# W_O turned by VectorE in the head, x of group 0 loaded third, the weight product behind the first y products

**Profile.** The page is one execution under the profiler, slowest core; times in us unless marked ns, Lnnn a source line. Parts: engine busy times, 40 slices in busy tenths (PEclk is TensorE's granted clock), DMA queues, the critical chain, the costliest instruction groups (busy, mean ns, idle before and its releaser), DMA issues.

```text
span 592.6 us, 8992 instructions
## 1 busy us (share of the span) xinstructions
PE 569.6 (96%) x2826; PEld 476.8 (80%) x2826; DVE 434.8 (73%) x993; ACT 344.7 (58%) x677; POOL 171.5 (29%) x180
## 2 busy tenths in 40 slices
PE   8999999999999999999999999999999999999923
PEld 7888788888888888888888888888888888888812
DVE  4734678787787778687787778687787779688573
ACT  4644445656664755657665655657565655657434
POOL 1121415060421515060421516060431505060111
PEclk9999999999999999999999999999999999999976
DMA  8870607426172736426172736427172736402111
GB/s 285 169 117 1 72 0 72 142 38 128 51 136 77 96 116 69 144 39 127 47 131 81 92 121 71 142 36 125 51 126 87 88 124 67 146 1 88 56 71 71
DMA packets 152247, 54.79 MB, mean 92 GB/s; under 512 B 133797, under 2 KB 133797, under 8 KB 152229
## 3 DMA queue, kind: packets, MB, share of 16 engines
q1 hardware_dynamic: 152064, 54.54, 44.0%
q10 hardware_dynamic: 164, 0.03, 0.0%
HBM read 37.78 MB, written 16.78 MB: 92 GB/s over the span
## 4 chain that ended last, share of the span: by engine, by line
PE 95%; DVE 2%; POOL 1%; ACT 1%; issue 0%; POOLq 0%; DVEq 0%
PE ring L910 66%; PE p_banks L821 11%; PE o_bank L821 8%; PE ring L843 3%; PE turn_bank L940 2%; PE turn_bank L821 2%; PE turn_bank L954 1%; POOL xt_pair L337 1%; PE p_banks L849 1%; ACT x_res L480 1%; DVE x_res L746 0%; POOL rstd L376 0%; POOL p_mix L356 0%; PE p_banks L815 0%; POOL rstd L363 0%
## 5 line engine op out<-in xcount | busy, mean ns | idle before, releaser
L356 POOL TENSOR_TENSOR p_mix<-p_sb,p_far 64x256 f32<-64x256 f32 x64 | 46.9, 732 | 279.2 <-ACT p_far L467 276.7
L910 PE MATMUL ring<-xt_hi,tri_hi 128*128 128x512 f32 x320 | 126.1, 394 | 1.3 <-POOL xt_pair L337 1.3
L910 PE MATMUL ring<-xt_hi,tri_lo 128*128 128x512 f32 x320 | 124.8, 390 | 0.0
L910 PE MATMUL ring<-xt_pair,tri_hi 128*128 128x512 f32 x320 | 124.6, 389 | 0.0
L555 DVE TENSOR_TENSOR y_both<-ring,y_both 128x512 fp32r<-128x512 f32 x128 | 87.1, 690 | 42.0 <-ACT y_both L390 35.7
L337 POOL TENSOR_TENSOR xt_pair<-xt_raw,xt_hi 128x512 fp32r<-128x512 f32 x64 | 88.8, 1398 | 60.8 <-ACT xt_hi L426 58.7
L910 PE MATMUL ring<-wvo_hi,xt_hi 128*128 128x512 f32 x256 | 102.8, 402 | 0.0
L910 PE MATMUL ring<-wvo_hi,xt_pair 128*128 128x512 f32 x256 | 100.4, 392 | 0.0
L910 PE MATMUL ring<-wvo_lo,xt_hi 128*128 128x512 f32 x256 | 100.3, 392 | 0.0
L390 ACT CAST y_both<-ring 128x512 fp32r<-128x512 f32 x128 | 73.2, 583 | 38.0 <-PE ring L910 37.6
L390 ACT CAST u_hi<-ring 128x512 fp32r<-128x512 f32 x64 | 37.4, 584 | 84.1 <-PE ring L910 84.1
(11 more groups left out here) (148 smaller groups left out, 804.1 us busy)
## 6 DMA issues: line engine op xcount, KB each, us to landing
x_in<-in_x_dram SPq DMA_DIRECT2D x64, 256.0 KB, 5.7
x_res<-in_x_dram SPq DMA_DIRECT2D x16, 1024.0 KB, 5.3
out_dram<-x_res SPq DMA_DIRECT2D x64, 256.0 KB, 2.0
x_res<-in_L_gnn_W_lang_dram SPq DMA_DIRECT2D x4, 256.0 KB, 3.6
x_in<-in_L_gnn_W_O_dram SPq DMA_DIRECT2D x4, 256.0 KB, 5.4
x_res<-in_L_gnn_W_grav_dram SPq DMA_DIRECT2D x4, 256.0 KB, 5.9
xt_raw<-in_L_gnn_W_V_dram SPq DMA_DIRECT2D x4, 256.0 KB, 6.7
mask<-in_adj_dram ACTq DMA_DIRECT2D x2, 16.0 KB, 5.7
```

The source lines that it names most:

```text
L356: nc.gpsimd.tensor_tensor(p_mix[rows, pair], p_sb[rows, pair, :, :, h, :], p_far[rows, pair], ALU.add).then_inc(mix_ready, 1)
L910: done = nc.tensor.matmul(dst[:], lhs_t, rhs, start=m == 0, stop=m == len(terms) - 1)
```

**Old kernel.**

| what | value |
|---|---|
| median of 3 runs | 594.7 us (594.21 to 594.96) |
| profiled execution, its own time | 594.38 us |
| span of the profiled execution | 592.6 us |
| TensorE busy with matmuls | 569.6 us, 96% of the span |
| VectorE, ScalarE, GpSimd busy | 434.8, 344.7, 171.5 us |
| chain that ended last | 95% TensorE, 2% VectorE, 1% GpSimd, 1% ScalarE |
| one 128x512 hi eviction of y on ScalarE | 583 ns |
| one 128x512 lo eviction of y on VectorE | 690 ns |
| waits of TensorE in the first 90 us | 1.5 us at the start, 1.3 us ahead of y of group 1 |

**Task.**

```
x: (128, 64, 512) f32, adj: (64, 64); W_*: (512, 512)
z_l, z_g, v = x W_lang^T, x W_grav^T, x W_V^T
A_l = relu(zn zn^T) off the diagonal, zn = z_l / |z_l|
A_g = exp(-d2 / 2 sigma^2) off the diagonal, d2 from z_g z_g^T
K   = w_l rownorm(A_l * adj) + (1 - w_l) rownorm(A_g * adj)
out = layernorm(x + (K v) W_O^T)
```

**Patch.** W_O is loaded as 32x32 blocks into the buffer of the grav weight, turned by VectorE like x, and split from SBUF; its TensorE transposes are gone. The load order becomes lang, grav, x of group 0, W_V, W_O. W_V goes to the buffer of the lang weight. The weight product stands behind the y products of group 0 and ahead of its inner products and of the first u fill, in the two `p_bank`s, `turn_bank` and `o_bank`. ScalarE and VectorE take x of group 0 ahead of the lang triangle, and rows of the grav triangle in turn with chunks of W_V. The first four y fills wait for the lang triangle's banks, the lang y for the whole lang triangle, and the third fill for the whole grav triangle.

```diff
 SyncE
-            for k, w in (("lang", w_lang), ("o", w_o), ("grav", w_grav), ("v", w_v)):
+            load_weight("lang", w_lang)
+            load_weight("grav", w_grav)
...
-            sp.wait_ge(ring_ready, W_O_AT + C)
             load_squares(0)
-            for g, name in ((0, "lang"), (1, "grav")):
-                sp.wait_ge(w_hi[name], C)
-                sp.wait_ge(w_lo[name], C)
-                load_residual(g)
+            sp.wait_ge(w_hi["lang"], C)
+            sp.wait_ge(w_lo["lang"], C)
+            load_weight("v", w_v)
+            sp.wait_ge(w_hi["grav"], C)
+            sp.wait_ge(w_lo["grav"], C)
+            for q in range(QUADS):
+                sp.dma_start(x_res[1][q * SQ:(q + 1) * SQ].rearrange("s c (j r) -> s c j r", r=SQ),
+                             w_o_sq[q]).then_inc(wo_loaded, DMA)
             sp.wait_ge(xt_turned, C)
             load_squares(1)
+            sp.wait_ge(w_hi["v"], C)
+            sp.wait_ge(w_lo["v"], C)
+            load_residual(0)
+            sp.wait_ge(wo_turned, C)
+            load_residual(1)
 ScalarE, head
             weight_hi("grav")
+            for c in range(C):
+                transposed_hi(0, 0, c)
             act.wait_ge(scalars_spread, 1)
             (two Exp)
             for r in range(C):
                 triangle_hi(LANG, r)
-            stage_hi(W_O_AT, wo_t_hi)
-            weight_hi("v")
             for r in range(C):
                 triangle_hi(GRAV, r)
-            for c in range(C):
-                transposed_hi(0, 0, c)
-            stage_hi(W_VO_AT, wvo_hi)
+                weight_hi("v", (r,))
 ScalarE, group 0
                 take_hi("y", LANG, 3)
+                if first:
+                    turned_wo_hi(0)
+                    turned_wo_hi(1)
                 take_hi("y", LANG, 0)
                 take_hi("y", GRAV, 0)
+                if first:
+                    turned_wo_hi(2)
+                    turned_wo_hi(3)
...
-                take_hi("u", 0)
-                copy_p(0)
+                if first:
+                    for r in range(C):
+                        hi_of_bank(wvo_hi[:, r, :], vo_banks[r][:], W_VO_AT + r + 1)
+                    copy_p(0)
+                    take_hi("u", 0)
 VectorE, head (in group 0 it follows ScalarE's order with the lo parts)
             weight_lo("grav")
+            for c in range(C):
+                turn_squares(0, c)
             for r in range(C):
                 triangle_lo(LANG, r)
-            stage_lo(W_O_AT, wo_t_hi, wo_t_lo)
-            weight_lo("v")
             (gates)
             for r in range(C):
                 triangle_lo(GRAV, r)
-            for c in range(C):
-                turn_squares(0, c)
-            stage_lo(W_VO_AT, wvo_hi, wvo_lo)
+                weight_lo("v", (r,))
+            for c in range(C):
+                turn_wo(c)
 TensorE
-            pe.wait_ge(ident_ready, 1)
-            for c in range(C):
-                pe.wait_ge(w_loaded["o"][c], DMA)
-            for c in range(C):
-                if c == C - 1:
-                    pe.wait_ge(exps_ready, 2)
-                transpose_chunk(head[(W_O_AT + c) % HEAD], raw["o"], c)
             pe.wait_ge(w_lo["grav"], C)
             (grav triangle; its last row now waits for exps_ready)
-            pe.wait_ge(w_lo["v"], C)
-            (weight product)
+            def weight_products():
+                pe.wait_ge(ident_ready, 1)
+                pe.wait_ge(w_lo["v"], C)
+                pe.wait_ge(wo_lo_done, C)
+                pe.wait_ge(ring_lo, FIRST)
+                (the same 48 matmuls, into vo_banks)
 TensorE, group 0
+                if first:
+                    weight_products()
+                    pe.wait_ge(ring_lo, W_VO_AT + 2)
+                    inner_products(0)
+                    inner_products(1)
+                    fill("u", 0)
```

More of the change, by code:

```diff
@@ L73, in graph_attention_kernel @@
     LAST_Y = USES[7]
+    EARLY = USES[0:4]
     RING = 4
[L77 to L80, removed]
+    LANG_AT, GRAV_AT = 0, C
+    FIRST = 2 * C
+    W_VO_AT = FIRST + 2 * C
+    BEFORE = FIRST + C
+    assert len(USES) % RING == 0 and BEFORE % RING == 0 and C == RING
     SQ = 32
@@ L85, in graph_attention_kernel @@
     x_sq = x.rearrange("b n d -> (b n) d").rearrange("(g j s) (c q r) -> g q s c j r", g=G, s=SQ, c=C, r=SQ)
+    w_o_sq = w_o.rearrange("(j s) (c q r) -> q s c j r", s=SQ, c=C, r=SQ)
     x_t = x.rearrange("b n d -> (b n) d").rearrange("(g t p) d -> g p t d", t=T, p=P)
@@ L132, in graph_attention_kernel @@
         u_lo = [sb(f"u_lo{i}", [P, T, D], F32R) for i in range(2)]
-        raw = {"lang": x_res[0], "grav": x_res[1], "v": xt_raw, "o": x_in}
+        raw = {"lang": x_res[0], "grav": x_res[1], "v": x_res[0], "o": x_res[1]}
         split = {
@@ L178, in graph_attention_kernel @@
         head = ring + p_bank + [turn_bank, o_bank]
-        w_loaded = {k: [sem(f"w_{k}_loaded{c}") for c in range(C)] for k in ("lang", "grav", "v", "o")}
+        vo_banks = p_bank + [turn_bank, o_bank]
+        w_loaded = {k: [sem(f"w_{k}_loaded{c}") for c in range(C)] for k in ("lang", "grav", "v")}
+        wo_loaded = sem("wo_loaded")
+        wo_turned, wo_hi_done, wo_lo_done = sem("wo_turned"), sem("wo_hi_done"), sem("wo_lo_done")
         w_hi = {k: sem(f"w_{k}_hi") for k in split}
@@ L218, in graph_attention_kernel, with uses_to @@
         normed = sem("normed")
-        def uses_to(i, use):
-            return BEFORE + len(USES) * i + USES.index(use) + 1
+        def uses_to(i, use, first=False):
+            return (FIRST if first and use[0] == "y" else BEFORE) + len(USES) * i + USES.index(use) + 1
         def bank_of(use):
@@ L244, in each_iteration @@
         def each_iteration(eng, body):
-            body(0, 0, finish=False, close=False)
+            body(0, 0, finish=False, close=False, first=True)
             body(1, 1, close=False)
@@ L259, in _, with load_weight @@
         def _(sp):
-            for k, w in (("lang", w_lang), ("o", w_o), ("grav", w_grav), ("v", w_v)):
+            def load_weight(k, w):
                 for c in range(C):
                     sp.dma_start(raw[k][:, c, :], weight_rows(w)[:, c, :]).then_inc(w_loaded[k][c], DMA)
+            load_weight("lang", w_lang)
+            load_weight("grav", w_grav)
             def load_squares(g):
@@ L342, in _, with body @@
                 transposed_lo(0, 0, c)
-            def body(i, parity, main=True, finish=True, close=True, last=False):
+            def body(i, parity, main=True, finish=True, close=True, last=False, first=False):
                 def lo_of_next(c):
@@ L382, in _, with weight_hi @@
         def _(act):
-            def weight_hi(k):
-                for c in range(C):
+            def weight_hi(k, chunks=range(C)):
+                for c in chunks:
                     act.wait_ge(w_loaded[k][c], DMA)
@@ L394, in triangle_hi @@
                 act.wait_ge(ring_ready, n + 1)
-                done = nc.scalar.mul(tri_hi[:, k, row_start[r], :], head[n % HEAD][:, 0:P], 0.5)
+                done = nc.scalar.mul(tri_hi[:, k, row_start[r], :], head[n][:, 0:P], 0.5)
                 if r < C - 1:
@@ L398, in triangle_hi @@
                         tri_hi[:, k, row_start[r] + 1:row_start[r] + C - r, :].rearrange("p b d -> p (b d)"),
-                        head[n % HEAD][:, P:(C - r) * P])
+                        head[n][:, P:(C - r) * P])
                 done.then_inc(ring_hi, 1)
@@ L407, in _, with turned_wo_hi, transposed_hi @@
             weight_hi("grav")
-            def stage_hi(at, dst):
-                for c in range(C):
-                    hi_of_bank(dst[:, c, :], head[(at + c) % HEAD][:], at + c + 1)
+            def turned_wo_hi(c):
+                act.wait_ge(wo_turned, c + 1)
+                nc.scalar.copy(wo_t_hi[:, c, :], xt_raw[:, c, :]).then_inc(wo_hi_done, 1)
+            def transposed_hi(g, parity, c):
+                act.wait_ge(xt_turned, C * g + c + 1)
+                nc.scalar.copy(xt_hi[parity][:, c, :], xt_raw[:, c, :]).then_inc(xt_hi_done, 1)
+            for c in range(C):
+                transposed_hi(0, 0, c)
             act.wait_ge(scalars_spread, 1)
@@ L417, in _, with body @@
                 triangle_hi(LANG, r)
-            stage_hi(W_O_AT, wo_t_hi)
-            weight_hi("v")
             for r in range(C):
                 triangle_hi(GRAV, r)
-            def transposed_hi(g, parity, c):
-                act.wait_ge(xt_turned, C * g + c + 1)
-                nc.scalar.copy(xt_hi[parity][:, c, :], xt_raw[:, c, :]).then_inc(xt_hi_done, 1)
-            for c in range(C):
-                transposed_hi(0, 0, c)
-            stage_hi(W_VO_AT, wvo_hi)
-            def body(i, parity, main=True, finish=True, close=True, last=False):
+                weight_hi("v", (r,))
+            def body(i, parity, main=True, finish=True, close=True, last=False, first=False):
                 def take_hi(*use):
@@ L438, in take_hi @@
```

(106 more changed lines are left out.)

**Estimate beforehand.** The prediction took TensorE to bound the kernel from the lang triangle to the first y product. Removing W_O's transposes gains 1.8 us, idle time and waits cost 0.8 us, so 1.0 us gained gives 593.7 us, range 592.5 to 595.9 us.

**Outcome.** Change in run time: +0.46%.

| what | before | after |
|---|---|---|
| median of 6 runs | 594.23 us (593.59 to 594.96) | 597.12 us (595.57 to 598.14) |
| profiled execution, its own time | 594.38 us | 596.49 us |
| span of the profiled execution | 592.6 us | 594.8 us |
| waits of TensorE ahead of y products | 1.3 us | 2.9 us |

The kernel became slower: the ratio after to before is 1.0046, 95% interval 1.0030 to 1.0062. The two profiles differ by 2.2 us of span, and 2.05 us of that is there when y of group 1 starts (65.15 us before, 67.20 us after). So the loss lies in the head and in group 0.

What follows compares the result with a forecast made beforehand.

Steps and rivals of the forecast that it cites:

- W_O's transposes go, 1.8 us at most: Ahead of the grav triangle, TensorE's W_O transposes, from 13.99 to 15.81 us, go; the ceiling of the gain is 1.8 us.
- The weight product costs the same in either place: On TensorE, the weight product's 48 matmuls, from 23.47 to 34.45 us, only move and cost 11.0 us in either place.
- x needs 10.7 us from its first issue to its first turn, as before, so it is turned from 15.6 us: Load of x of group 0: issued behind lang and grav at about 4.9 us, turned from 15.6 us, ready at 22.1 us.
- From the first turn to GpSimd's last lo part it is 6.5 us: Group 0's x, from first turn to the end of GpSimd's lo parts: 6.5 us, so x is ready at 22.1 us.
- A near tie, 0.4 us idle: Ahead of group 0's y: TensorE ends the grav triangle at about 21.7 us, x is ready at 22.1, some 0.4 us idle.
- No term for the clock: Around group 0's y products, the forecast counted some 0.4 us of idle time and gave no cost for a slower clock.
- 0.4 us for waits on the triangles and on ring banks: Up to group 0's y: ScalarE and VectorE hold more work, so another 0.4 us of grav triangle and ring bank waits.
- The way to a slower time: x lands 3 us late, 596.5 us: x's blocks, issued while 2 MB of weights move, land some 3 us later, delaying triangle evictions and y; about 596.5 us.
- the likeliest case: Whole kernel: 593.7 us, 1.0 us gained; chances 0.38 faster by over 0.2%, 0.46 within 0.2%, 0.16 slower by over 0.2%.

**Why the prediction was wrong.**

The main cause of the slower time is that x of group 0 lands too late. Turned from 17.3 us, it leaves TensorE idle for 1.68 us ahead of the first y product, and the granted clock then halves for some 3 us, which adds 1.73 us to the y products of group 0. Together that is more than the 1.43 us by which the grav triangle ended sooner. With x loaded as plain rows, so that it was turned from 12.8 us, both went, and the kernel took 591.85 us, against 594.23 us before and 597.12 us changed. (In that run group 0 is not turned rightly, so it measures the cause and is no fix.)

The prediction was 593.7 us, in a range of 592.5 to 595.9 us; the measured 597.12 us is slower than all of it. Two steps failed, the landing of x and the price of idle time; the others held or nearly so.

- *W_O's transposes go, 1.8 us at most.* Right in kind. The grav triangle ended 1.43 us sooner; the lang triangle and the grav triangle were each some 0.2 us longer in that execution. With x as plain rows the kernel took 2.1 us less than the one before, 0.8 us of it a shorter lang triangle in the profiles (7.89 against 8.65 us).
- *The weight product costs the same in either place.* Right: from the end of the y products to y of group 1 it is 27.98 us, against 28.08 us before with the product added.
- *x needs 10.7 us from its first issue to its first turn, as before, so it is turned from 15.6 us.* This is the first step that failed. It measured 12.8 us, and x, issued at 4.55 us, was turned 1.7 us later than forecast. The 10.7 us came from a stretch in which x's blocks had the queue to themselves; in the new order they are issued while two weights of 1 MB each are still moving. The table by windows of the kernel after shows it (window, length, granted clock, DMA share, GB/s):

```profile
4.00:6.00 2.00, 1.00 0.98 337
6.00:8.00 2.00, 1.00 1.01 385
8.00:10.00 2.00, 1.00 1.33 196
10.00:12.00 2.00, 1.00 1.56 123
```

  Up to 8 us the 16 engines move 337 to 385 GB/s, which is the weights; x's blocks, with 123 GB/s between 10 and 12 us, come behind them. The packets say it directly. x's megabyte goes as 8192 packets of 128 bytes, the weights' as packets of 2 KB. These are the counts for the kernel after, from 4.5 to 8 us and from 8 to 16 us, and for the kernel before, from 16 to 17.4 us and from 17.4 to 25.8 us:

```profile
DMA packets 711, 1.29 MB, mean 370 GB/s; under 512 B 79, under 2 KB 79, under 8 KB 711
DMA packets 8511, 1.24 MB, mean 154 GB/s; under 512 B 8436, under 2 KB 8436, under 8 KB 8511
DMA packets 1, 0.02 MB, mean 12 GB/s; under 512 B 0, under 2 KB 0, under 8 KB 0
DMA packets 8283, 1.10 MB, mean 131 GB/s; under 512 B 8256, under 2 KB 8256, under 8 KB 8283
```

  The 79 small packets of the first row are of 4 bytes each and none is x's; x's 8192 are all in the second row and in the fourth. In the kernel after, x's first packet starts at 8.1 us, 3.55 us behind the first issue, and the last ends at 16.0 us; in the kernel before, the first starts at 17.5 us, 1.5 us behind the first issue, and the last ends at 25.8 us. So the blocks took 7.9 and 8.3 us to move, and the 2.05 us by which the landing grew are the wait of the first packet for the weights. x's time counts from when the weights are in and not from its issue. The Trainium skill, in "DMA: Bandwidth & Descriptors", section "Queues, rings and completion order", says that each engine consumes the descriptors of a ring in order, and these packets agree.
- *From the first turn to GpSimd's last lo part it is 6.5 us.* Right: 23.80 - 17.32 = 6.48 us.
- *A near tie, 0.4 us idle.* It was 1.68 us, as the error of x's landing carries over one for one less what the triangles were late.
- *No term for the clock.* This is the second step that failed, and it is worth 1.73 us. The sum priced idle time at its own length. With x in time but TensorE made to pause for 2.33 us, the clock halved all the same, y of group 0 took 1.37 us longer, and the kernel took 596.25 us, 4.4 us above the run without the pause. With matmuls added to the triangle, so that only 0.77 us of idle time was left, the clock stayed whole. Without the slow clock the error in x's landing alone would have left the kernel at about 595 us, inside the range; that is an estimate from the terms of the profiles (594.38 - 1.43 + 1.68 + 0.17 - 0.10 us, and up to 0.4 us of waits that the slow clock hides).
- *0.4 us for waits on the triangles and on ring banks.* It is hidden in the changed kernel by the slow clock. With the clock whole, waits of 0.3 us for the grav triangle and 0.1 us for a ring bank show, so the allowance was about right.
- *The way to a slower time: x lands 3 us late, 596.5 us.* The late landing of x was the right mechanism, and the sum for the likeliest case should have held it. That 596.5 us comes near the measured 597.12 us is luck: x was 1.7 us late and not 3, and the clock, which this way does not name, made up the rest.

Two things stay open. The idle stretch's own price and the clock's were not parted in time: with the clock mended alone the kernel took 596.53 us, not resolved from 597.12 us, with x 1.0 us later in the profiled execution. And x was turned at 17.3, 17.6 and 18.3 us in three traces with the same loads: in the latest one the second of SyncE's four issues of x took 4.94 us, against 3.48 us in the changed kernel, and the DMA engines moved only 26 GB/s between 10 and 11 us. Why they paused there is not known.

**What to carry to other kernels.**

When a transfer is moved ahead in the order of loads, take its time from when the bytes ahead of it are in, not from its issue, and take its rate from its own packets: here 1 MB in 32x32 blocks moved at a third of the rate of weights. Work that seems only to move (here 11 us of weight product) may have been what covered a transfer; before moving it, list what then ends last in its place. And an idle stretch of TensorE costs more than its length where the granted clock falls behind it, so price a near tie at more than the idle time.

**What the runs showed of the hardware.**

The clock did not follow the length of the idle stretch alone. It fell to the 1.2 GHz level after stretches of 1.18, 1.68 and 2.33 us, each behind or between the narrow matmuls of the grav triangle. It stayed at 2.4 GHz after the 1.25 us ahead of y of group 1 in all traces, which stand behind full-width u products, and through the same narrow matmuls where no idle stretch followed. What sets the two kinds apart wasn't tried.

The same megabyte of x, as rows of 2 KB in place of blocks with runs of 128 bytes, moved at the rate of weights. With plain rows its 512 packets, counted in the order of issue, run from 8.6 to 11.4 us, behind the weights here too. This is the table by windows of the run with plain rows (window, length, granted clock, DMA share, GB/s):

```profile
8.00:10.00 2.00, 1.00 1.05 403
10.00:12.00 2.00, 1.00 1.06 383
```

That is 383 to 403 GB/s. The blocks needed 7.9 us for the same megabyte, an estimate of 133 GB/s, with the DMA engines fully busy in both. The Trainium skill, in "DMA: Bandwidth & Descriptors", section "Why small descriptors are slow (HBM only)", names a fixed overhead for each packet as one of two reasons; the rates here agree in direction, and no run parts the two.
